# Projecting Q in native fp32, adding the K and Q bias by a matmul and the V bias to the contexts, and roping straight from PSUM

## The diff under test

Q is projected from the unsplit fp32 operands with one native fp32 matmul for each block of 128 input columns; its weights are no longer split. The bias of K and Q is split into a high row and a low row of an otherwise zero tile, and a matmul against ones adds it in PSUM. The V bias is added to the context columns. VectorE ropes straight from PSUM in four operations; ScalarE writes two slots of the stack at once, GpSimd writes the low slot. VectorE takes over the second half of each key copy.

```diff
             for j in range(TB):
                 sp.dma_start(xk[:, j, :], x_keys[j * P:(j + 1) * P, :]).then_inc(s_x[j], 16)
             sp.dma_start(selectors_sb[:, :], selectors).then_inc(s_sel, 16)
+            sp.wait_ge(s_bias_pad, 1)
+            for row in (0, STRIP):
+                sp.dma_start(bias_raw[row:row + 1, :, :].rearrange("p j n -> p (j n)"), qkv_b[0:2 * E].partition_broadcast(1)
+                             ).then_inc(s_bias_in, 16)
+            sp.dma_start(bias_rows[:, :], qkv_b[2 * E:3 * E].rearrange("(k p) -> k p", p=P)).then_inc(s_bias_in, 16)
...
-            sp.dma_start(qkvb_sb[:, :, :], qkv_b.partition_broadcast(P)).then_inc(s_rope_in, 16)
...
@@ gpsimd
-            for part, k in POOL_LOW[0:6]:
-                weights_low(part, k)
-            pool.wait_ge(s_rope_in, 32)
-            for u in range(KQ_UNITS):
-                rope_sin_part(u)
-                if u < KB:
-                    weights_low(*POOL_LOW[6 + u])
+            def stack_low(u):
...
+                tile, low = (qc, 1) if kind == "q" else (kc[:, j], 3)
+                pool.tensor_tensor(tile[:, :, low, :], rot[:, u % 2, :, :], tile[:, :, 0, :], ALU.subtract).then_inc(s_kql, 1)
+            weights_low(0, 0)
+            weights_low(0, 1)
+            pool.wait_ge(s_wql, 2)
+            pool.wait_ge(s_bias_hi, 1)
+            low = slice(STRIP, STRIP + 1)
+            pool.tensor_tensor(bias_parts[low, :, :], bias_raw[low, :, :], bias_parts[low, :, :].bitcast(F32), ALU.subtract
+                               ).then_inc(s_bias, 1)
+            pool.wait_ge(s_bias, 1)
+            weights_low(0, 2)
+            weights_low(0, 3)
+            for k in range(3):
+                weights_low(1, k)
+            stack_low(0)
+            weights_low(1, 3)
+            for u in range(1, KQ_UNITS):
+                stack_low(u)
...
-            for j in (1, 2):
-                pool.wait_ge(s_vcp, j)
-                pool.tensor_tensor(v_sb[:, j, :, 0:D], v_sb[:, j, :, 0:D],
-                                   qkvb_sb[:, 2, :].rearrange("p (h d) -> p h d", h=H), ALU.add).then_inc(s_vb, 1)
@@ scalar
+            act.wait_ge(s_bias_in, 48)
+            act.activation(bias_parts[:, :, :], bias_raw[:, :, :], ACT.Copy).then_inc(s_bias_hi, 1)
             copy_mod_row(0)
...
-            weights_high(1, 0)
-            for k in range(1, KB):
+            for k in range(KB):
                 weights_high(1, k)
-            for k in range(KB):
-                weights_high(2, k)
...
-                dst = qc[:, :, 0, :] if kind == "q" else kc[:, j, :, 0, :]
-                act.activation(dst, rot[:, u % 2, :, :], ACT.Copy).then_inc(s_kqh, 1)
+                dst = qc[:, :, 0:SLOTS:3, :] if kind == "q" else kc[:, j, :, 0:2, :]
+                act.activation(dst, rot[:, u % 2, :, :].unsqueeze(2).to_broadcast([P, H, 2, D]), ACT.Copy).then_inc(s_kqh, 1)
...
             stack_high(0)
-            weigh(0)
             stack_high(1)
-            copy_keys(0)
+            weigh(0, range(0, 2))
             stack_high(2)
-            copy_keys(1)
+            copy_keys(0, 0)
             stack_high(3)
+            copy_keys(1, 0)
             stack_high(4)
-            copy_keys(2, range(1))
-            copy_keys(3, range(1))
-            copy_keys(2, range(1, 2))
+            copy_keys(2, 0)
+            weigh(0, range(2, KB))
+            copy_keys(3, 0)
...
@@ vector
-            for part, k in DVE_LOW[0:2]:
-                weights_low(part, k)
-            dve.wait_ge(s_rope_in, 32)
-
-            for u in range(KQ_UNITS):
-                add_bias(u)
-                if u >= 2:
-                    stack_low(u - 2)
-                rope_cos_part(u)
-                if u >= 1:
-                    rope_add(u - 1)
-            rope_add(KQ_UNITS - 1)
-            stack_low(KQ_UNITS - 2)
-            stack_low(KQ_UNITS - 1)
+            def rope(u):
+
                 dve.wait_ge(s_qkv, u + 1)
                 if u >= 2:
+                    dve.wait_ge(s_kql, u - 1)
...
+                unit = ps[:, UNIT_BANKS[u], :].rearrange("p (h d) -> p h d", h=H)
...
+                dve.tensor_tensor(rot2[:, u % 2, :, 0:half], unit[:, :, half:D], sin[:, :, 0:half], ALU.mult).then_inc(s_rs, 1)
+                dve.tensor_tensor(rot2[:, u % 2, :, half:D], unit[:, :, 0:half], sin[:, :, half:D], ALU.mult).then_inc(s_rs, 1)
+                dve.tensor_tensor(rot[:, u % 2, :, :], unit, cos, ALU.mult).then_inc(s_ev, 1)
+                dve.wait_ge(s_rs, 2 * (u + 1))
                 dve.wait_ge(s_ev, u + 1)
                 dve.tensor_tensor(rot[:, u % 2, :, :], rot[:, u % 2, :, :], rot2[:, u % 2, :, :], ALU.add).then_inc(s_rope, 1)
+                dve.wait_ge(s_rope, u + 1)
+
+            def copy_keys(j):
+
+                dve.wait_ge(s_kt, 2 * j + 2)
+                dve.tensor_copy(kt[:, PAIRS // 2:PAIRS, j * P:(j + 1) * P],
+                                ps16[BANKS_T[f"k{j}"][1]][:, :].rearrange("p (a s) -> p a s", s=P)).then_inc(s_kc[1], 1)
+
+            dve.wait_ge(s_rope_in, 16)
+            for u in range(3):
+                rope(u)
+            rope(3)
+            copy_keys(0)
+            rope(4)
+            copy_keys(1)
+            copy_keys(2)
...
                 for w in range(4 * g, 4 * g + 4):
                     row_maximum(w)
+                    if w == 2:
+                        copy_keys(3)
...
-                dve.tensor_copy(ct[:, ks.start:ks.stop, :],
-                                ps[:, BANK_CT, ks.start * P:ks.stop * P].rearrange("p (k n) -> p k n", n=P)).then_inc(s_ctc, 1)
+                dve.wait_ge(s_bias_v, 1)
+                dve.tensor_tensor(ct[:, ks.start:ks.stop, :],
+                                  ps[:, BANK_CT, ks.start * P:ks.stop * P].rearrange("p (k n) -> p k n", n=P),
+                                  bias_v[:, ks.start:ks.stop].unsqueeze(2).to_broadcast([P, len(ks), ROWS]), ALU.add
+                                  ).then_inc(s_ctc, 1)
@@ tensor
+                    if kind == "q":
+                        pe.wait_ge(s_wq, 16)
+                        pe.matmul(ps[:, UNIT_BANKS[u], :], h32[:, k, 0:S:SHARE], wq32[:, k, :], start=k == 0, stop=False,
+                                  skip_group_check=True)
+                        continue
...
                 if ks[-1] == KB - 1:
+                    if kind != "v":
+                        pe.wait_ge(s_bias, 1)
+                        mm = pe.matmul(ps[:, UNIT_BANKS[u], :], ones_r[:, :], bias_parts[:, BIAS[kind], :], start=False, stop=True,
+                                       skip_group_check=True)
                     mm.then_inc(s_qkv, 1)
```

More of the change, by code:

```diff
@@ L91, in adaln_block @@
         twos = sb("twos", [P, P])
+        ones_r = sb("ones_r", [P, P], F32R)
+        bias_v = sb("bias_v", [P, KB])
+        bias_rows = sb("bias_rows", [KB, P])
         ones = sb("ones", [P, 1])
@@ L147, in adaln_block @@
         place = ExitStack()
-        qkvb_sb = sb("qkvb_sb", [P, 3, E], F32, place)
+        bias_parts = sb("bias_parts", [P, 2, E], F32R, place)
         place.close()
@@ L154, in adaln_block @@
         xk = sb("xk", [P, TB, E], F32, first)
+        h32 = sb("h32", [P, KB, S], F32, first)
+        wq32 = sb("wq32", [P, KB, E], F32, first)
         lo_place = ExitStack()
-        h32 = sb("h32", [P, KB, S], F32, lo_place)
-        wq_raw = sb("wq_raw", [P, 3, KB, E], F32, lo_place)
+        wkv_raw = sb("wkv_raw", [P, 2, KB, E], F32, lo_place)
         lo_place.close()
+        wkv_lo = sb("wkv_lo", [P, 2, KB, E], F32R, first)
         h_lo = sb("h_lo", [P, KB, S], F32R, first)
-        wq_lo = sb("wq_lo", [P, 3, KB, E], F32R, first)
         h_hi = sb("h_hi", [P, KB, S], F32R, first)
-        wq_hi = sb("wq_hi", [P, 3, KB, E], F32R, first)
-        qk = sb("qk", [P, 2, H, D], F32, first)
+        wkv_hi = sb("wkv_hi", [P, 2, KB, E], F32R, first)
         rot = sb("rot", [P, 2, H, D], F32, first)
         rot2 = sb("rot2", [P, 2, H, D], F32, first)
+        bias_raw = sb("bias_raw", [P, 2, E], F32, first)
         first.close()
@@ L190, in adaln_block @@
         ps_all = ps[:, :, :].rearrange("p b n -> p (b n)")
-        BANK_WARM = 4
+        BANK_WARM, BANK_BIAS = 4, 6
         BANKS_MOD = [7, 5, 7, 5, 7, 5, 6, 3]
@@ L205, in adaln_block @@
         KQ_UNITS = TB + 1
-        PARTS = {"k": 0, "q": 1, "v": 2}
-        POOL_LOW = [(0, 0), (0, 1), (0, 2), (0, 3), (1, 0), (1, 1), (2, 0), (2, 1), (2, 2), (2, 3)]
-        DVE_LOW = [(1, 2), (1, 3)]
+        PARTS = {"k": 0, "v": 1}
+        BIAS = {"q": 0, "k": 1}
+        ACT_COPIES = [(j, 0) for j in range(TB)]
         C2_CUTS = [0, 5 * P, 10 * P, INTER]
@@ L229, in adaln_block @@
         s_sel = sem("selectors_loaded")
-        s_rope_in = sem("qkv_b_and_rotary_tables_loaded")
+        s_bias_in = sem("qkv_b_loaded")
+        s_bias_pad = sem("qkv_b_cleared")
+        s_bias_hi = sem("qkv_b_high")
+        s_bias = sem("qkv_b_parts")
+        s_bias_t = sem("v_bias_transposed")
```

(109 more changed lines are left out.)

15 lines of the change are left out of this document (4 added, 11 removed).

## The program it belongs to

```python
h = _layernorm(x, axis=-1) * (1 + ca) + sa
qkv = h @ qkv_w + qkv_b                       # (2, 512, 1536)
q, k, v = jnp.split(qkv, 3, axis=-1)          # each reshaped to (b, s, 32, 16)
q, k = _rope(q, cos, sin), _rope(k, cos, sin) # [x1*cos - x2*sin, x2*cos + x1*sin]
scores = jnp.einsum('bqhd,bkhd->bhqk', q, k) * scale + causal_mask
probs = softmax(scores)
ctx = jnp.einsum('bhqk,bkhd->bqhd', probs, v).reshape(b, s, e)
x = x + ga * (ctx @ out_w + out_b)
# then a second layer norm and a block-sparse FFN of width 1792, with w1, w2 and a rank-16 selector
```

## Baseline

| | |
|---|---|
| time, median of 3 runs | 137.94 us (137.66 to 138.15) |
| the profiled execution: its own time, its span | 138.2 us, 136.3 us |
| spans of the eight cores | 132.7 to 136.3 us |
| busy share of the span | PE 83%, VectorE 81%, GpSimd 70%, ScalarE 54% |
| chain of waits by engine | PE 44%, VectorE 37%, issue 9%, DMA 4%, ScalarE 3% |
| largest lines in that chain | L1272 7%, L861 6%, L342 5%, L343 4%, L344 4%, L872 3%, L871 2%, L838 2% |

### Profiler output for the unedited kernel

One profiled execution on the slowest core, in us unless ns is written; L12 is line 12 of the kernel. 1 busy time (PEld: TensorE's weight loads), 2 busy tenths in 40 slices (PEclk: granted clock), 3 DMA queues, 4 the chain that ended last, 5 costly groups with the idle time before them and its releaser, 6 DMA issues.

```text
span 136.3 us, 2469 instructions; the slowest of 8 cores (132.7 to 136.3 us)
## 1 busy us (share of the span) xinstructions
PE 113.4 (83%) x906; PEld 81.6 (60%) x906; DVE 110.0 (81%) x209; ACT 73.8 (54%) x133; POOL 95.0 (70%) x77
## 2 busy tenths in 40 slices
PE   0765989999947877299999999999796799996990
PEld 0764864668836556055454555578654578795990
DVE  3479243499999999966998999987769799999952
ACT  6202063297063652494985987889955699110200
POOL 8994112377899969703783999996599399999200
PEclk9997555799997799977999999999999999999999
DMA  4899999989991000000002999999999600000002
GB/s 81 139 317 306 317 332 288 191 264 312 329 213 49 0 0 5 0 0 0 2 0 33 288 267 325 299 301 325 333 289 396 244 4 0 0 5 0 0 0 77
DMA packets 13003, 21.56 MB, mean 158 GB/s; under 512 B 1424, under 2 KB 4496, under 8 KB 12992
## 3 DMA queue, kind: packets, MB, share of 16 engines
q1 hardware_dynamic: 12992, 21.41, 53.4%
HBM read 21.15 MB, written 0.26 MB: 157 GB/s over the span
## 4 chain that ended last, share of the span: by engine, by line
PE 44%; DVE 37%; issue 9%; DMA 4%; ACT 3%; SPq 1%; DVEq 0%
PE ps L1272 7%; DVE rot L861 6%; PE ps L342 5%; DMA xk<-in_x_keys 4%; PE ps L344 4%; PE ps L343 4%; PE ps L1305 4%; PE ps L1335 4%; DVE kc L872 3%; PE ps L1211 3%; PE ps L1368 3%; DVE since_first L1050 2%; PE ps L1105 2%; DVE wq_lo L838 2%; DVE kc L871 2%
## 5 line engine op out<-in xcount | busy, mean ns | idle before, releaser
L440 POOL TENSOR_TENSOR wq_lo<-wq_raw,wq_hi 128x512 fp32r<-128x512 f32 x10 | 15.4, 1544 | 13.3 <-ACT wq_hi L553 13.3
L911 DVE CUSTOM_DVE_ANT_0 masked<-ps,masks_sb 128x512 bf16<-128x512 f32 x32 | 20.8, 683 | 3.2 <-PE ps L1272 3.1
L522 POOL TENSOR_TENSOR w_lo<-w,w_hi 128x512 fp32r<-128x512 f32 x12 | 18.2, 1556 | 2.2 <-ACT w_hi L707 2.2
L342 PE MATMUL ps<-wq_hi,h_lo 128*128 128x512 f32 x36 | 17.0, 473 | 0.1
L344 PE MATMUL ps<-wq_hi,h_hi 128*128 128x512 f32 x36 | 15.6, 433 | 0.0
L343 PE MATMUL ps<-wq_lo,h_hi 128*128 128x512 f32 x36 | 15.5, 432 | 0.0
L658 ACT ACTIVATE probs<-ps 128x512 f32<-128x512 f32 (+1 forms) x16 | 11.1, 704 | 2.3 <-PE ps L1311 2.3
L1272 PE MATMUL ps<-kt,qt 64*128 64x512 f16 x32 | 11.5, 402 | 0.3 <-DVE row_max L911 0.3
L518 POOL TENSOR_TENSOR w_lo<-w,w_hi_later 128x512 fp32r<-128x512 f32 (+1 forms) x9 | 9.6, 1096 | 2.5 <-ACT w_hi_later L675 2.5
L1180 PE MATMUL ps<-halves_sb,kc 128*128 128x128 f16 x64 | 4.8, 229 | 7.7 <-DVE kc L872 7.7
L342 PEld LDWEIGHTS ps<-wq_hi,h_lo 128*128 128x128 f32 x36 | 7.9, 219 | 3.8 <-issue 2.9
(11 more groups left out here) (170 smaller groups left out, 330.5 us busy)
## 6 DMA issues: line engine op xcount, KB each, us to landing
wm<-in_wmod SPq DMA_DIRECT2D x4, 1024.0 KB, 15.8
w<-in_w1t SPq DMA_DIRECT2D x3, 1024.0 KB, 13.8
w<-in_w2t SPq DMA_DIRECT2D x3, 1024.0 KB, 16.0
wm<-in_wmod SPq DMA_DIRECT2D x4, 512.0 KB, 9.6
wq_raw<-in_qkv_w SPq DMA_DIRECT2D x2, 1024.0 KB, 14.6
xk<-in_x_keys SPq DMA_DIRECT2D x4, 256.0 KB, 5.8
wq_raw<-in_qkv_w SPq DMA_DIRECT2D x4, 256.0 KB, 9.8
ow<-in_out_w SPq DMA_DIRECT2D x1, 1024.0 KB, 11.3
```

Source lines behind the costliest of these rows:

```text
L342: eng.matmul(out_ap, l_lo, r_hi, start=k == 0, stop=False, skip_group_check=True)
L440: pool.tensor_tensor(wq_lo[:, n, k, :], wq_raw[:, n, k, :], wq_hi[:, n, k, :].bitcast(F32), ALU.subtract).then_inc(s_wql_pool, 1)
L522: pool.tensor_tensor(w2_lo[:, m, :], w2[:, m, :], w2_hi[:, m, :].bitcast(F32), ALU.subtract).then_inc(s_w2l_pool, 1)
L911: dve.tensor_tensor_reduce(masked[:, w % 3, :], ps[:, BANKS_A[w], :], mask_q, 1.0, LOWEST, ALU.add, ALU.max, row_max[:, w:w + 1]).then_inc ...
```

## Timing with the edit

Change in run time: -5.5%.

| | before | after |
|---|---|---|
| time, median of 10 runs | 138.13 us (137.10 to 139.92) | 130.58 us (129.70 to 130.98) |
| ratio, 95% interval | | 0.945 (0.941 to 0.949) |
| the profiled execution: its own time, its span | 138.2 us, 136.3 us | 129.7 us, 127.9 us |
| first score matmul, on the slowest core | 60.58 us | 51.94 us |
| first score matmul, median of the eight cores | 57.7 us | 51.6 us |

What follows compares the result with a forecast made beforehand. VectorE was taken to bound 34 to 60 us; 8.5 us saved there, partly offset by 2.7 us on TensorE and 1.5 us of tail, was put at scores 6 us sooner, less 0.5 us: 132.4 us, range 130.0 to 135.6.

Steps and rivals of the forecast that it cites:

- VectorE sets the pace between 34 and 60 us: Before the first scores: VectorE bounds the kernel, TensorE waits 7.7 us for the key stack's low halves, later stages follow.
- The rope passes from 25 down to 18 us: VectorE's work on K and Q tiles: bias and stack passes go, half sine products and key copies come, 25 to 18 us.
- The mis-sized term: VectorE's rope additions, claimed to stay at 8.2 us, still slowed by GpSimd beside them.
- VectorE starts 1.5 us sooner: Start of VectorE's rope: two weight subtractions, 2% of the chain, leave VectorE, so it can start about 1.5 us sooner.
- TensorE gains 2.7 us of work: Projections on TensorE: native query 4.3 us for 12 matmuls at 0.23 us, five bias matmuls 1.2 us, 2.7 us more in all.
- the scores begin 6 us sooner: First score matmul, at 60.58 us before: expected 6 us sooner, with value tiles, weight loads and all later stages following.
- 8.5 less 2.7 and less 1.5: Before the scores: 8.5 us saved on VectorE, 2.7 us added on TensorE, about 1.5 us added behind the last tile.
- the forecast had 1.5: Query projection on TensorE: native matmuls at 4.3 us in place of 12 matmuls at a pitch of 0.23 us.
- Half a microsecond is lost among the row maxima: Score stage: one more key copy lands between the row maxima and costs 0.5 us.
- The way to slower: GpSimd's strided 16-bit subtraction takes 5 us a tile, scores start near 63.5 us, kernel ends at 141 us; slower 0.08.
- its main term: VectorE's rope and stack passes before the scores: counted as 18 us in place of 25.
- the faster row: Profile row of VectorE's bias pass, which reads PSUM: its 679 ns was taken as the price of the cosine product.

## Looking back

### Why the prediction was right, and where it missed

The change took the kernel from 138.13 to 130.58 us, ratio 0.945. The main cause is that VectorE ropes K and Q from PSUM and no longer from a copy in SBUF. When a kernel let VectorE add the bias and read the tile from a copy in SBUF, its three products took 14.4 us and the kernel 138.9 to 143.7 us; with the same passes and the biased tile left in PSUM, they took 7.6 us and the kernel 128.96 us.

The profiled executions show it on all eight cores, apart from the clock later in the kernel. This is when VectorE took up the first K tile, when the first score matmul started, and what lay between, each as the median of the eight cores, in us:

| kernel | first K tile | first scores | between |
|---|---|---|---|
| before | 30.4 | 57.7 | 27.4 |
| changed | 31.7 | 51.6 | 19.8 |
| changed, bias added by VectorE into a copy in SBUF | 28.2 | 54.2 | 26.2 |
| changed, bias added by VectorE in place in PSUM | 28.8 | 50.2 | 21.4 |
| changed, both stack passes back on VectorE | 32.1 | 51.9 | 19.8 |
| changed, query back in three passes | 33.6 | 52.4 | 18.8 |
| changed, both of these undone | 33.4 | 54.1 | 20.7 |

The stage from the first K tile to the first scores was 27.4 us before. With the copy in SBUF all the rest of the change but the bias matmul shortens it by 1.2 us; the tile in PSUM shortens it by 4.9 us more. In these kernels the sine products are VectorE's already, so taking them off GpSimd is not what did it by itself. The stack passes, which a count of passes makes a large part, are worth nothing in the stage by themselves, and 1.9 us once the query is in three passes too. The kernel with both undone still took 133.36 us, a gain of 3.2% out of 5.5%. The half key copies on VectorE and the V bias on the contexts were not undone by any run.

Point by point:

- **VectorE sets the pace between 34 and 60 us, and all later work follows the first scores.** Right. From the first scores to the end of the core it took 75.9 us before and 75.8 us after, at the median.
- **The rope passes from 25 down to 18 us.** Right in kind and too high. The cosine product took 0.68 us and each half sine product 0.42 us, as foreseen from a row that read PSUM. The mis-sized term is the additions: they were taken to stay at 8.2 us and took 5.6 us; GpSimd, which no longer makes the sine products, runs beside fewer of them. With 2.1 us of key copies the passes came to 15.3 us.
- **VectorE starts 1.5 us sooner.** This step failed, though the slowest cores seem to bear it out, with 32.10 us in place of 33.77. That core had TensorE at half clock from 20 to 25 us before. At the median of the cores VectorE took up the first tile 1.3 us later, at 31.7 us. Its own subtractions were gone, but it now waited for the first tile's bias matmul, 2.1 us on the slowest core, and the bias work ahead of it was not counted: with the bias added by VectorE in PSUM it began at 28.8 us.
- **TensorE gains 2.7 us of work, which takes from the gain, so the scores begin 6 us sooner.** They began 8.6 us sooner on the slowest cores and 6.2 us at the median, and that 6.2 lies so near to 6 is in part luck: the passes saved 10 us and not 7, and the start was later and not sooner. The sum itself doesn't give 6 either, since 8.5 less 2.7 and less 1.5 is 4.3. What set the size was TensorE. It had waited 7.7 us for the key stack, and the stage became 7.5 us shorter at the median, with TensorE busy throughout. That its new work counts is right: the stage with the query in three passes is 1.0 us shorter than with the native one, where the forecast had 1.5. But on the slowest cores its busy time between 30 us and the scores was 22.0 us both times, since its mean granted clock rose from 0.93 to 1.00 when the waits went. The clock was missing from the sum.
- **Half a microsecond is lost among the row maxima.** The extra key copy is there, with 0.69 us in the chain that ended last, but the way from the first score to the projection of the contexts did not grow: 35.8 us before and 35.3 us after on the slowest cores.
- **The way to slower was a GpSimd subtraction of 5 us a tile.** It took 1.16 us.

What the prediction did not see is why its main term was right. It counted the passes taken off VectorE, and it used the faster row for operations from PSUM as a price. It did not ask why that row was the faster one. When the stack passes alone were put back, the kernel took 1.2 us more, at the edge of the noise, and not the 4 us and more that counting gives. It also missed a cost: GpSimd's 2.36 us subtraction on one partition held a VectorE operation for 2.1 us on the slowest core, and its 0.96 us clearing at the start pushed its later fills by 0.9 us and VectorE's normalizations behind them by as much, from 11.63 to 12.50 us. With the bias added in PSUM by VectorE neither is there, and the kernel came out 0.9 points below the changed one, where the two intervals only just meet.

The Trainium skill, "SBUF — State Buffer", section "Who interferes with whom", says that a VectorE instruction with two SBUF inputs contends with a GpSimd instruction that reads SBUF, one blocking the other whole, and that one with at most one SBUF input outside the two-port modes does not. The runs agree: in all eight kernels, on every core, operations of 128 x 512 with the bias or the rotary table from SBUF and the tile from PSUM took 0.67 to 0.70 us, and the products and additions with both in SBUF 0.68 to 1.79 us.

It stays open how much of the loss with the copy in SBUF, at the cores with a lower clock, is owed to TensorE's waits; only the 3 us and more at equal clock are shown to be the kernel's own. On three cores of its profiled execution TensorE had a clock of 0.82 to 0.88 from 60 to 90 us, and they took 78.6 to 82.5 us from the first scores to their end, where the other five took 76.0 to 76.5.

### What to carry to other kernels

Where VectorE and GpSimd work side by side, look at the place of each operand before counting passes. Here an elementwise chain that starts from a matmul was best kept in PSUM, an added bias too, with the second operand from SBUF. Before moving work to GpSimd, ask which VectorE operation runs beside it, however small the GpSimd operation is. When a bound engine is relieved, compare the gain with the idle time of the next one and with its clock. And where the slowest of several cores gives the time, read the start and the length of a stage on all of them: a start that is sooner on the slowest core can be later on most.

### What the runs showed of the hardware

- A GpSimd operation on one partition can hold a VectorE operation on 128 for nearly its whole length. A subtraction of 1 x 1024 took 2.36 us and stretched a VectorE subtraction of 128 x 512 from 0.69 to 2.83 us, and, when moved, four VectorE normalizations from 2.86 to 4.96 us.
- A GpSimd fill holds even a tiny VectorE operation. In the changed kernel's timeline from 8 to 13 us, an operation on 4 elements a partition ends with the fill, at 11.83 and 11.81 us. In the kernel before the two ended at 10.95 and 10.94 us.

```profile
8.29 3.52 POOL L447 MEMSET qt<- 128x4096 f16 x1
...
9.40 2.43 DVE L786 TENSOR_SCALAR moments<-moments 128x4 f32<-128x4 f32 x1
```

- In native fp32 a matmul of 512 columns took 0.86 us at full clock (3.43 us for four in the chain of waits), against a pitch of 0.23 us for each of the three passes. So four native ones cost TensorE 0.7 us more than twelve passes, and they save the splitting on the other engines.
- VectorE can add to a PSUM bank in place at the price of any pass over it, 0.70 us for 128 x 512.
- Cores with the same program can part by TensorE's clock in one short stretch. In the kernel with the bias subtraction moved ahead, the four cores with 1.00 from 20 to 25 us took 124.8 to 126.0 us, and the four with 0.50 took 128.2 to 129.6 us. In the kernel before, two cores had 0.50 and 0.68 there and took 136.3 and 136.1 us, and the six with 1.00 took 132.7 to 134.3 us. In the changed kernel no such gap is seen: three cores with 0.55 to 0.60 took 127.3 to 127.8 us, the others 125.1 to 127.9 us.
